# Second attention with scores from x and the head matrix times itself, a transposed gate, and the first weight decoding in other places

## What was changed

- Scores: before, Q and K were both made by a product with the head matrix Wh. Now Wh times its own transpose (`hh`) is made once, the keys are `hh` times the context, and the scores multiply the keys with the transposed x itself (`xf`, a full-precision copy by ACT), without a query product. `hh` costs two small matmuls and two copies ahead of the keys, in the first layer's end.
- The gate is made transposed (features on the partitions) and stays so. Gamma and beta become one number per partition and go in as scale and bias of the eviction of the transposed output (`zt`). The two GpSimd passes per chunk that made `shift` and `gate*gamma` are gone, as are the two DVE passes that used them; in their place stand `norm_rows` on the output in PSUM, one multiplication of `zt` with the gate, a rounding and a subtraction.
- The attention's output is no longer copied out of PSUM: statistics and norm read it there.
- The first half of the norms of the second attention goes to ACT.
- The first FFN's last square is added by the matmul of the mean square instead of GpSimd, and ACT rather than DVE scales that mean.
- Weight decoding: slot 0 is decoded in three places (`codes` ahead of the residual, `signed` and `scaled` later), its low part is made by DVE, and the decoding of slot 1 moves from the attention into the first turn of the second FFN.

The diff, cut (the sizes of tiles, semaphores, and the host's layouts are left out):

```diff
-                s = slice(c * BPC, (c + 1) * BPC)
-                pool.wait_ge(g1_done, (c + 1) * BPC // 2)
-                pool.tensor_tensor(shift[:, s, :], gate[:, s, :], beta[:, None, :].broadcast_to([P, BPC, D]),
-                                   ALU.mult).then_inc(gated, 1)
-                pool.wait_ge(gated, 2 * c + 1)
-                pool.tensor_tensor(gate[:, s, :], gate[:, s, :], gamma[:, None, :].broadcast_to([P, BPC, D]),
-                                   ALU.mult).then_inc(gated, 1)
-            rstd(4)
-            low_weights(0, 0)
-            rstd(5)
...
+            for h in range(H1):
+                act.wait_ge(hh_full, h + 1)
+                act.activation(hh[:, h, :], bank[2 + h][:, 0:P], ACT.Copy).then_inc(hh_done, 1)
...
+            for c in range(NC):
+                act.wait_ge(ms_full, c + 1)
+                act.activation(va[:, c * BPC:(c + 1) * BPC], bank[c][:, 0:BPC], ACT.Identity, bias=epsf[:, 0:1],
+                               scale=1.0 / HID0).then_inc(ms_scaled, 1)
             for turn, j in enumerate(V1_ORDER):
                 h, c = divmod(j, NC)
...
-            xt_high(3, [0])
-            for c in range(NC):
-                for r in range(c * BPC // 2, (c + 1) * BPC // 2):
-                    act.wait_ge(g1_full, r + 1)
-                    act.activation(gate[:, 2 * r:2 * r + 2, :].rearrange("p b d -> p (b d)"), bank[r],
-                                   ACT.Relu).then_inc(g1_done, 1)
-                if c == 0:
-                    xt_high(3, [1])
-                for h in range(H1):
-                    act.wait_ge(q1_full, c * H1 + h + 1)
-                    act.activation(q1t[:, h, cols(c)], bank[4 + c * H1 + h], ACT.Copy).then_inc(q1_done, 1)
+            norm_rows(3, 0, x_rows)
+            def rows_turned(c):
+                for e in range(KT):
+                    act.wait_ge(xt_full[3], c * KT + e + 1)
+                    act.activation(xf[:, e, cols(c)], bank[c * KT + e], ACT.Copy).then_inc(xf_done, 1)
+            for c in range(NC):
+                rows_turned(c)
+                xt_high(3, [c])
             high_weights(0, 0, after_down=False)
-            for j in range(H1 * NC):
-                c, h = divmod(j, H1)
-                act.wait_ge(o1_full, j + 1)
-                act.activation(o1[:, BPC * c:BPC * (c + 1), h, :], bank[j].rearrange("p (b e) -> p b e", e=P),
-                               ACT.Copy).then_inc(o1_done, 1)
-            xt_high(4)
-            norm_rows(5, 0)
+            for j in range(NC * KT):
+                c, e = divmod(j, KT)
+                act.wait_ge(g1_full, j + 1)
+                act.activation(gate1(e, c), bank[6 + e], ACT.Relu).then_inc(g1_done, 1)
+            act.wait_ge(in_small, 48)
+            norm_rows(4, 0, o_rows)
+            for c in range(NC):
+                for e in range(KT):
+                    act.wait_ge(xt_full[4], c * KT + e + 1)
+                    act.activation(zt[:, e, cols(c)], bank[4 + c * KT + e], ACT.Identity, bias=beta[:, e:e + 1],
+                                   scale=gamma[:, e:e + 1]).then_inc(shifted, 1)
+                for e in range(KT):
+                    act.wait_ge(gated, c * KT + e + 1)
+                    split_hi(xth[:, e, cols(c)], zt[:, e, cols(c)]).then_inc(xt_hi[4], 1)
+            norm_rows(5, 0, x_rows)
...
                     if i == 0:
                         dve.scalar_tensor_tensor(out=xtl[:, e, cols(c)], in0=bank[j], scalar=normw[:, e:e + 1],
                                                  in1=hi, op0=ALU.mult, op1=ALU.subtract).then_inc(xt_lo[i], 1)
+                    elif i == 3:
+                        dve.wait_ge(xf_done, j + 1)
+                        dve.tensor_tensor(xtl[:, e, cols(c)], xf[:, e, cols(c)], hi, ALU.subtract).then_inc(xt_lo[i], 1)
                     else:
                         dve.tensor_tensor(xtl[:, e, cols(c)], bank[j], hi, ALU.subtract).then_inc(xt_lo[i], 1)
@@ -865,30 +887,6 @@
                     hidden_rows(f, i * 4 + u, u)
-            def mean_squares(c):
-                s = slice(c * BPC, (c + 1) * BPC)
-                dve.wait_ge(ms_full, c + 1)
-                dve.tensor_scalar(va[:, s], bank[c][:, 0:BPC], 1.0 / HID0, EPS_F32,
-                                  ALU.mult, ALU.add).then_inc(ms_scaled, 1)
-            mean_squares(0)
-            for c in range(NC):
-                dve.wait_ge(ms_rstd, c + 1)
-                for b in range(c * BPC, (c + 1) * BPC):
-                    dve.wait_ge(f["down_full"], b // 2 + 1)
-                    dve.scalar_tensor_tensor(out=x[:, b, :], in0=bank[4 + b // 2][:, (b % 2) * D:(b % 2 + 1) * D],
-                                             scalar=rs[:, b:b + 1], in1=x[:, b, :], op0=ALU.mult,
-                                             op1=ALU.add).then_inc(f["down_done"], 1)
-                if c:
-                    norm_rows(3, c - 1, x_rows)
-                else:
-                    mean_squares(1)
...
@@ -903,11 +901,13 @@
                                   ALU.logical_shift_left).then_inc(f["mag"], 1)
                 dve.tensor_scalar(sgn[:, :], code[:, :], 0x00080008, 12, ALU.bitwise_and,
                                   ALU.logical_shift_left).then_inc(f["mag"], 1)
+            def signed(j):
                 dve.wait_ge(f["mag"], j * 2 + 2)
                 dve.tensor_tensor(mag[:, :], mag[:, :], sgn[:, :], ALU.bitwise_or).then_inc(f["or"], 1)
...
                 dve.wait_ge(f["or"], j + 1)
-            def scaled(j, slot):
                 dve.wait_ge(f["slot_ready"], j)
                 val = mag[:, :].bitcast(F16).rearrange("p (w o) -> p o w", o=2)
                 for o in range(2):
@@ -915,8 +915,19 @@
                                              op0=ALU.mult, op1=ALU.mult).then_inc(f["wf_ready"], 1)
             codes(0, 0, 32)
+            for c in range(NC):
+                dve.wait_ge(ms_rstd, c + 1)
+                for b in range(c * BPC, (c + 1) * BPC):
+                    dve.wait_ge(fs[0]["down_full"], b // 2 + 1)
+                    dve.scalar_tensor_tensor(out=x[:, b, :], in0=bank[4 + b // 2][:, (b % 2) * D:(b % 2 + 1) * D],
+                                             scalar=rs[:, b:b + 1], in1=x[:, b, :], op0=ALU.mult,
+                                             op1=ALU.add).then_inc(fs[0]["down_done"], 1)
+                dve.wait_ge(fs[0]["down_done"], (c + 1) * BPC)
+                norm_stats(3, c, x_rows, EPS_LN)
+            signed(0)
+            norm_rows(3, 1, x_rows)
+            xt_low(3, [0])
             scaled(0, 0)
-            codes(1, 1, 32)
             for h in range(H1):
                 dve.wait_ge(s1_full, h + 1)
@@ -926,39 +937,29 @@
                                               op0=ALU.mult, op1=ALU.max))
                 dve.tensor_scalar(a1m[:, h, :], a1m[:, h, :], 1.0, None, ALU.max).then_inc(a1_ready, 1)
-            def o_rows(b):
-                return o1[:, b, :, :].rearrange("p h e -> p (h e)")
-            def group_rows(c, step):
-                dve.wait_ge(gated, 2 * (c + 1))
-                if step == 1:
-                    dve.wait_ge(rstd_ready[4], c + 1)
-                    dve.wait_ge(g_step, BPC * (c + 1))
-                for b in range(c * BPC, (c + 1) * BPC):
-                    if step == 0:
-                        dve.scalar_tensor_tensor(out=o_rows(b), in0=o_rows(b), scalar=mv[:, b, 0:1], in1=gate[:, b, :],
-                                                 op0=ALU.subtract, op1=ALU.mult).then_inc(g_step, 1)
-                    else:
-                        dve.scalar_tensor_tensor(out=xn[:, b, :], in0=o_rows(b), scalar=rs[:, b:b + 1],
-                                                 in1=shift[:, b, :], op0=ALU.mult, op1=ALU.add).then_inc(xn_ready[4], 1)
-            dve.wait_ge(o1_done, H1)
-            norm_stats(4, 0, o_rows, EPS_GN)
-            group_rows(0, 0)
-            group_rows(0, 1)
-            dve.wait_ge(o1_done, NC * H1)
-            norm_stats(4, 1, o_rows, EPS_GN)
-            xt_low(4, [0])
-            group_rows(1, 0)
-            group_rows(1, 1)
+            xt_low(3, [1])
+            for c in range(NC):
+                dve.wait_ge(o1_full, (c + 1) * BPC // 2)
+                norm_stats(4, c, o_rows, EPS_GN)
+            dve.wait_ge(f["w_hi"], 1)
+            dve.tensor_tensor(sll[:, 0, :, :], wf[:, :, :], slh[:, 0, :, :].bitcast(F32),
+                              ALU.subtract).then_inc(f["slot_ready"], 1)
+            norm_rows(4, 1, o_rows)
+            for c in range(NC):
+                dve.wait_ge(g1_done, KT * (c + 1))
+                for e in range(KT):
+                    dve.wait_ge(shifted, c * KT + e + 1)
+                    dve.tensor_tensor(zt[:, e, cols(c)], zt[:, e, cols(c)], gate1(e, c), ALU.mult).then_inc(gated, 1)
+                for e in range(KT):
+                    dve.wait_ge(xt_hi[4], c * KT + e + 1)
```

(162 more changed lines are left out.)

19 lines of the change are left out of this document (7 added, 12 removed).

## What the kernel has to compute

```python
Q = jnp.einsum('bshd,hde->bshe', xh, Wh)
K = jnp.einsum('bshd,hde->bshe', kh, Wh)
V = jnp.einsum('bshd,hde->bshe', vh, Wh)
scores = jnp.einsum('bshe,bthe->bhst', Q, K) / jnp.sqrt(jnp.float32(hd))
Dn = _decay_masks(h, s)
masked = scores * Dn[None, :, :, :]
A = jnp.maximum(jnp.abs(masked.sum(axis=0)), 1.0)
O = jnp.einsum('hst,bthe->bshe', A, V).reshape(b, s, dim)
mu = O.mean(axis=-1, keepdims=True)
var = O.var(axis=-1, keepdims=True)
Y = (O - mu) / jnp.sqrt(var + GN_EPS) * gn_gamma + gn_beta
W = jax.nn.relu(x @ wg_w)
return W * Y @ wo_w
```

## Where the time went without the edit

| what | before |
| --- | --- |
| median of three runs | 374.21 us |
| the profiled execution, its time | 371.5 us |
| its span | 369.7 us |
| busy in the span: PE, DVE, ACT, POOL | 322.7, 275.7, 152.9, 104.7 us |
| granted clock, 176 to 186 us, as a share of full speed | 1.00 |
| granted clock, 186 to 196 us | 0.90 |
| granted clock, 196 to 206 us | 0.76 |
| PE busy, 186 to 196 us | 3.84 of 10 us |
| DVE busy, 186 to 196 us | 9.83 of 10 us |
| PE busy, 227 us to the end | 138.78 of 142.70 us |
| DVE busy, 227 us to the end | 98.66 of 142.70 us |

### Its profile

The page is one execution under the profiler, slowest core; times in us unless marked ns, Lnnn a source line. Parts: engine busy times, 40 slices in busy tenths (PEclk is TensorE's granted clock), DMA queues, the critical chain, the costliest instruction groups (busy, mean ns, idle before and its releaser), DMA issues.

```text
span 369.7 us, 5957 instructions
## 1 busy us (share of the span) xinstructions
PE 322.7 (87%) x2256; PEld 265.2 (72%) x2256; DVE 275.7 (75%) x486; ACT 152.9 (41%) x224; POOL 104.7 (28%) x77
## 2 busy tenths in 40 slices
PE   7859895868678999989957758999999999999995
PEld 5757764546556788877843646888888888888884
DVE  1596997885598788879695996776759495777764
ACT  3655569999146454533422116312121221312130
POOL 1084442220022444453550511303030303213030
PEclk9989999999999999999996999999999999999999
DMA  7900022110023000000002000202020201200003
GB/s 232 365 3 0 2 86 87 48 40 2 2 71 99 4 0 0 0 2 1 0 4 83 0 3 0 85 2 85 0 87 0 88 17 68 67 18 0 0 0 113
DMA packets 7101, 16.29 MB, mean 44 GB/s; under 512 B 808, under 2 KB 3240, under 8 KB 7080
## 3 DMA queue, kind: packets, MB, share of 16 engines
q1 hardware_dynamic: 5304, 14.56, 12.4%
q10 hardware_dynamic: 1776, 1.44, 1.2%
HBM read 14.95 MB, written 1.05 MB: 43 GB/s over the span
## 4 chain that ended last, share of the span: by engine, by line
PE 60%; DVE 23%; issue 9%; ACT 5%; POOL 3%; DVEq 0%; ACTq 0%; POOLq 0%
PE ps L1241 12%; PE ps L1242 12%; PE ps L1245 8%; PE ps L1257 6%; PE ps L1258 6%; PE ps L1260 4%; DVE stats L672 2%; DVE mx L739 2%; PE ps L995 2%; PE ps L997 2%; PE ps L996 2%; PE ps L1015 2%; DVE xtl L695 2%; PE ps L1003 1%; ACT xn L451 1%
## 5 line engine op out<-in xcount | busy, mean ns | idle before, releaser
L852 DVE TENSOR_TENSOR mid<-ps,gact 128x512 f32<-128x512 f32 x48 | 33.1, 690 | 42.4 <-PE ps L1245 34.7
L388 POOL TENSOR_TENSOR sll<-wf,slh 128x1536 fp32r<-128x1536 f32 x9 | 31.8, 3535 | 104.2 <-ACT slh L412 104.2
L632 ACT ACTIVATE gact<-ps 128x512 f32<-128x512 f32 x32 | 19.2, 600 | 90.8 <-PE ps L1245 90.8
L1241 PE MATMUL ps<-xth,slh 128*128 128x512 f32 x128 | 50.7, 396 | 0.0
L1242 PE MATMUL ps<-xtl,slh 128*128 128x512 f32 x128 | 50.6, 395 | 0.0
L1245 PE MATMUL ps<-xth,sll 128*128 128x512 f32 x128 | 50.5, 395 | 0.0
L1257 PE MATMUL ps<-slh,hidh 128*128 128x256 f32 x128 | 36.2, 282 | 0.1
L1258 PE MATMUL ps<-slh,hidl 128*128 128x256 f32 x128 | 36.0, 281 | 0.0
L1260 PE MATMUL ps<-sll,hidh 128*128 128x256 f32 x128 | 36.0, 281 | 0.0
L858 DVE TENSOR_TENSOR hidl<-mid,hidh 128x512 fp32r<-128x512 f32 x48 | 34.2, 712 | 1.7
L313 POOL TENSOR_TENSOR rs<-va,mhalf 128x4 f32<-128x4 f32 x10 | 10.3, 1026 | 80.5 <-DVE va L678 80.5
(11 more groups left out here) (180 smaller groups left out, 777.6 us busy)
## 6 DMA issues: line engine op xcount, KB each, us to landing
packed<-in_packed SPq DMA_DIRECT2D x9, 384.0 KB
scl<-in_scl SPq DMA_DIRECT2D x9, 384.0 KB
traw<-in_tern SPq DMA_DIRECT2D x4, 768.0 KB, 4.3
ct<-in_ctx SPq DMA_DIRECT2D x2, 512.0 KB, 7.1
x<-in_x ACTq DMA_DIRECT2D x2, 512.0 KB, 12.5
out<-x SPq DMA_DIRECT2D x4, 256.0 KB, 2.3
w<-in_w SPq DMA_DIRECT2D x1, 768.0 KB, 8.9
w<-in_w SPq DMA_DIRECT2D x1, 640.0 KB, 10.2
```

The lines of the kernel that those rows point to most:

```text
L388: pool.tensor_tensor(sll[:, slot, :, :], wf[:, :, :], slh[:, slot, :, :].bitcast(F32), ALU.subtract).then_inc(f["slot_ready"], 1)
L852: dve.tensor_tensor(mid[:, u % 2, :], bank[2 * (u % 2) + 1], gact[:, u % 2, :], ALU.mult).then_inc(f["pair_free"], 1)
L1241: pe.matmul(out, wts[0], xth[:, e, cols(c)], start=(e == 0), stop=False)
```

## Expected

The prediction took VectorE's program order, slowed by GpSimd, to set the end of the path from the first FFN's end to the second's first product. About 19 us removed less 5.5 added gave about 14 us gained: 360 us, 355 to 366.

## Measured

New time over old: 0.954, so faster.

The changed kernel takes 357.03 us in the median of four runs (356.36 to 357.61), against 374.34 us for the kernel before (373.64 to 374.64): a ratio of 0.954 with a 95% interval of 0.950 to 0.958, so about 17.3 us less. The profiled executions have spans of 355.0 and 369.7 us, 14.7 us apart.

What follows compares the result with a forecast made beforehand.

Steps and rivals of the forecast that it cites:

- main reason: From the first FFN's end to the second's first product, VectorE's program order sets the end, slowed by GpSimd; 63.1 us.
- The slowing of the first decoding: Second attention, VectorE: two masks at 2.1 us each and the OR at 2.0, slowed beside GpSimd, removed; about 6 us.
- The slowing of the gating pass: Second attention, VectorE: gating pass takes 4.91 us beside GpSimd's low weights, 1.66 before them; 3.3 us removed.
- The doubled time of the output product: Second attention, TensorE: output product slowed at the fallen clock, 0.76 of full speed from 196 to 206 us; about 2 us removed.
- the query product with its copies: Second attention's scores: the query product and its copies leave the path; about 3 us removed.
- Part of the gating passes: Second attention: part of the gating passes leaves the path; about 2 us removed.
- Moving the decoding: Second slot: 3.0 us removed, about 2 us waiting added in second FFN; codes ahead of residual add 2.0, 1 given back.
- The head matrix times itself: Ahead of the keys: the product of the head matrix with itself adds about 1 us.
- Low weights on VectorE: Making the low weights on VectorE adds about 1.5 us to the path.
- The feared way to end slower: ScalarE's new chain idles TensorE, whole stage at half clock: some 23 us more matmuls, about 383 us; slower's chance 0.03.
- The balance of 14 us: Whole path: about 19 us removed less about 5.5 us added, about 14 us gained.

## Looking back

### Why the prediction was right in its sum, and where it was not

The prediction was 360 us (355 to 366) with 0.94 for faster; measured were 357.03 us, down from 374.34. Its main reason held, some of its terms did not. Lengths below are of the second attention's stage, from VectorE's last hidden multiplication in the first FFN to the second FFN's first matmul, in one profiled execution of each kernel.

- The main cause. VectorE's chain of instructions ended the second attention, and GpSimd's passes over gate and weights held that chain up. With GpSimd's four gate passes left out of the old kernel (gamma then missing from the result) and its low-weight pass moved to VectorE, the stage fell from 66.3 to 54.9 us, 11.4 of the 17.5 us that the change takes out of it, and the time from 374.0 to 361.7 us. The other way round, three GpSimd multiplications that nobody reads, put beside the decoding in the new kernel with that decoding in its old place, took it from 359.4 to 369.3 us.
- "The slowing of the first decoding, about 6 us": with the gate passes left out, its four instructions took 3.02 us in place of 9.92, so 6.9. The prediction had left out the first of them, 1.56 in place of 0.95.
- "The slowing of the gating pass, 3.3 us": 4.91 us became 1.66 when GpSimd's pass over the low weights went to VectorE, and the stage fell by 4.0.
- "The doubled time of the output product, about 2 us": it went from 5.70 to 3.62 us, and to 3.98 with the gate passes alone left out. It goes with VectorE's lateness: TensorE had idled 6.56 us ahead of the 5.70 and not at all ahead of the other two, and with the three multiplications put in it idled 9.18 us and the product took 6.70.
- The step that the runs do not bear out is "the query product with its copies, about 3 us", as time of that product on the path. Scores from x, added to the old kernel without the gate passes and with the low weights on VectorE, gave 363.0 us against 361.7 without, and a stage of 55.4 us against 54.9, in which at most a microsecond of gain is hidden. The masking of the first head's scores came right after the decoding in both: VectorE set the end. What the traces show in its place is an order. Scores that read x itself need no low parts of it, so the changed kernel makes the second chunk's low parts behind the masking. With its decoding in the old place it masks the scores 23.5 us after the stage's start, that old kernel 27.8. Some of these 4.3 us may be other parts of the change, such as the norms on ScalarE; no run kept the query product in the new order.
- "Part of the gating passes, about 2 us" did not show. From the masking to the end of the stage the changed kernel takes 29.5 us, the old one 31.7, but the old one without GpSimd's passes and with the low weights on VectorE 27.2. So what the change puts in place of the gating passes (the transposed gate, gamma and beta in the eviction, the output read in PSUM, and low weights that now stand ahead of a norm) takes 2.4 us more than that kernel, which leaves gamma out. These parts were not tried one by one.
- Moving the decoding: predicted 3.0 us gained for the second slot, less 2 us of waiting in the second FFN and 1 net for the first slot's codes ahead of the residual, so nothing net. Put back as one run, it cost 2.8 us net: 4.4 in the stage, less 1.6 in the second FFN, where TensorE's wait in the first turn was 1.30 us. The codes ahead of the residual cost nothing net: the residual starts 4.53 us after the last hidden multiplication, 4.65 before. In the changed kernel VectorE waits 1.30 us for the scores, so the move pays only as far as the scores come early.
- "The head matrix times itself, about 1 us": from the last attention block's denominator to the low part of its transposed rows it takes 2.78 us in place of 2.29, 0.5 us.
- "Low weights on VectorE, about 1.5 us": the instruction takes 1.75 us, and a GpSimd power of four columns that meets it takes 2.44 us in place of 1.01, so that VectorE then waits 0.90 us for it.
- The feared way to end slower, ScalarE's new chain leaving TensorE idle and the stage at half clock (383 us), did not come. Over the changed kernel's stage the mean granted clock is 0.97 (0.95 before), and TensorE is busy 44.2 of 48.8 us, idle matmuls included.
- The balance of 14 us agrees with the spans of the two profiled executions, 14.7 us apart, in part by luck: the decoding's move brought more than forecast and the gating passes less. The other 2.6 us of the 17.3 go with the granted clock: the profiled execution of before had a mean of 0.984, its other timed runs that list one 0.950 to 0.975, the changed kernel's 0.983 to 0.990. So the profiled execution was one of the quicker ones, and a gain read from its rows comes out too small against the median. Where the clock falls in those other runs no trace shows.

### What to carry to other kernels

When one instruction has two durations in a profile, look at what GpSimd does beside it: the difference is a cost on VectorE's chain that no count of operations shows, and it can be tested by leaving the GpSimd pass out. A formula that saves a product is worth next to nothing in time while the engine that sets the end has other work queued up to that point; look for what it lets that engine put off, as the second chunk's low parts here. Work moved off a busy chain should go to a wait of that engine, as the low weights did, or where its delay is short, as the second slot's decoding did.

### What the runs showed of the hardware that was not expected

A GpSimd pass does not slow VectorE evenly; an instruction that suffers is held until the pass ends. In the old kernel four VectorE instructions in a row met four passes in a row, took 1.56, 2.65, 2.71 and 3.00 us (0.95, 0.56, 0.55 and 0.96 without the passes), and each ended 0.4 to 0.8 us after its pass. In the kernel with three passes put in, three took longer, however short they are alone. Which instructions suffer depends on where they read. Subtracting the high part of two transposed tiles took 1.29 us with one input in PSUM, which TensorE writes, although it ran beside a GpSimd pass (old kernel, VectorE's and GpSimd's timelines):

```profile
179.83 1.29 DVE L695 TENSOR_TENSOR xtl<-ps,xth 128x512 fp32r<-128x512 f32 x2 [3.03 <-ACT xth L412]
```

```profile
179.39 2.40 POOL L395 TENSOR_TENSOR shift<-gate,beta 128x1024 f32<-128x1024 f32 x1 [4.00 <-ACT gate L609]
```

With both inputs in SBUF, the core's on-chip memory, it took 4.21 us beside two passes, and 1.28 us in the same run with none beside it (the old kernel with scores from x alone). The Trainium skill, "SBUF — State Buffer", section "Who interferes with whom", says that an instruction of VectorE with two SBUF inputs, or in a two-port mode, shares a port pair with GpSimd that one of them holds for a whole instruction, while at most one SBUF input outside those modes does not contend. The traces agree, with the 1.29 and 4.21 us.

It goes the other way too. GpSimd's timeline of the changed kernel:

```profile
187.95 1.01 POOL L325 TENSOR_TENSOR rs<-va,mhalf 128x4 f32<-128x4 f32 x1 [11.87 <-DVE va L696]
...
189.89 2.44 POOL L325 TENSOR_TENSOR rs<-va,mhalf 128x4 f32<-128x4 f32 x1 [0.66 <-DVE va L696]
```

The same power of four columns takes 1.01 us beside statistics that read PSUM, and 2.44 us beside VectorE's low weights (189.72 to 191.47 us), which read two tiles in SBUF.
